# Gram matrix block-transposed in two parts, tail transposes moved ahead, two w_lo pieces on GpSimd

## The diff under test

The block transpose of the Gram matrix is cut at field 9: VectorE turns fields 0 to 8 first, copies one rectangle of 9 x 13 pairs from them (the first tail tile needs nothing else), and turns fields 9 to 25 later, ahead of piece 27, with the other copies behind it. The rectangle of 13 x 13 becomes one of 9 x 13 and one of 4 x 13. On VectorE the last two Gram groups and the first part of the transpose move from ahead of piece 26 to ahead of piece 25. TensorE's transpose of the first tail tile moves from ahead of piece 26 to ahead of piece 25, and that of the third from ahead of piece 27 to ahead of piece 28. The w_lo of pieces 26 and 28 (128 x 1024 each) goes from VectorE to GpSimd, which has nothing else to do by then, with a semaphore of its own.

```diff
 TENSOR_STEPS = sorted([(0, "T", 0)] + [(n, "P", g) for g, n in enumerate(PAIRS_AT)] +
                       [(22, "G", 0), (22, "G", 1), (23, "G", 2), (23, "G", 3),
-                       (26, "X", 0), (27, "X", 1), (27, "X", 2)], key=lambda step: step[0])
+                       (25, "X", 0), (27, "X", 1), (28, "X", 2)], key=lambda step: step[0])
...
-                      [(23, "G", 0), (24, "G", 1), (26, "G", 2), (26, "G", 3), (26, "S", 0), (26, "R", 0),
-                       (26, "X", 0), (28, "X", 1), (29, "X", 2)], key=lambda step: step[0])
+                      [(23, "G", 0), (24, "G", 1), (25, "G", 2), (25, "G", 3), (25, "S", 0),
+                       (26, "X", 0), (27, "S", 1), (28, "X", 1), (29, "X", 2)], key=lambda step: step[0])
...
+POOL_LOW = [26, 28]
+SPLIT_AT = 9
...
-    return [(0, 13, [(13, 1, 0), (13, 0, 1)]),
+    return [(0, 13, [(SPLIT_AT, 1, 0), (13, 0, 1)]),
+            (SPLIT_AT, 13, [(13 - SPLIT_AT, 1, 0), (13, 0, 1)]),
...
         def low_made(engine, n):
-            engine.wait_ge(w_lo_done, split_so_far(n))
+            by_pool = sum(m <= n for m in POOL_LOW)
+            if n in POOL_LOW:
+                engine.wait_ge(w_lo_pool, by_pool)
+            else:
+                engine.wait_ge(w_lo_done, split_so_far(n) - by_pool)
...
+            for n in POOL_LOW:
+                high_made(pool, n)
+                low_w(nc.gpsimd, n).then_inc(w_lo_pool, 1)
...
             def split_w(n):
-                if PIECES[n][0] == 0:
+                if PIECES[n][0] == 0 or n in POOL_LOW:
                     return
...
-            def turn_gram(_):
-                dve.wait_ge(gram_act, SETS)
-                dve.wait_ge(gram_dve, SETS)
-                nc.vector.transpose(square[:].rearrange("p (j i) -> p j i", i=QUAD),
-                                    gram[:].rearrange("p m j -> p j m")).then_inc(turned, 1)
-                dve.wait_ge(turned, 1)
-
-                dve.wait_ge(dense_in, 16)
-                for n in range(picks_before(0)):
-                    pick(n)
-
-            def pick_rest(_):
-                for n in range(picks_before(0), len(pair_blocks())):
-                    pick(n)
+            def turn_gram(half):
+                if half == 0:
+                    dve.wait_ge(gram_act, SETS)
+                    dve.wait_ge(gram_dve, SETS)
+                fields = slice(0, SPLIT_AT) if half == 0 else slice(SPLIT_AT, FIELDS)
+                nc.vector.transpose(square[:, QUAD * fields.start:QUAD * fields.stop].rearrange("p (j i) -> p j i",
+                                                                                                i=QUAD),
+                                    gram[:, :, fields].rearrange("p m j -> p j m")).then_inc(turned, 1)
+                dve.wait_ge(turned, half + 1)
+
+                if half == 0:
+                    dve.wait_ge(dense_in, 16)
+                first = picks_before(0)
+                for n in range(first) if half == 0 else range(first, len(pair_blocks())):
+                    pick(n)
```

More of the change, by code:

```diff
@@ L198, in build_program @@
         w_lo_done = sem("w_lo_done")
+        w_lo_pool = sem("w_lo_pool")
         w_used = sem("w_used")
@@ L583, in _ @@
             nc.vector.memset(tail[:, DENSE:DENSE + 1], 1.0)
-            in_order(VECTOR_STEPS, {"D": turn_group, "L": low_group, "G": read_pairs, "S": turn_gram, "R": pick_rest,
+            in_order(VECTOR_STEPS, {"D": turn_group, "L": low_group, "G": read_pairs, "S": turn_gram,
                                     "X": low_tail, "W": split_w})
```

## The computation

```python
z     = emb_tables[field_idx[None, :], x_sparse].reshape(B, 26 * 64)     # 26 gathered rows of 64 each
gram  = einsum('bik,bjk->bij', sparse_embed, sparse_embed)               # 26 x 26 for each row of the batch
inner = gram[:, iu, ju]                                                  # its 325 pairs above the diagonal
dnn_in = concatenate([x_dense, z, inner], axis=-1)                       # 13 + 1664 + 325 = 2002
h   = relu(dnn_in @ w1 + b1)                                             # w1: 2002 x 2002
out = sigmoid(h @ w2 + b2)
```

## Baseline

| what | us |
|---|---|
| time, median of 3 runs | 85.23 (83.51 to 85.47) |
| time of the profiled execution | 84.45 |
| its span, slowest core (core 5) | 82.6 |
| spans of the 8 cores | 79.7 to 82.6 |
| TensorE busy in the span | 67.8 (82%) |
| VectorE busy | 53.2 (64%) |
| ScalarE busy | 41.6 (50%) |
| GpSimd busy | 28.7 (35%) |

### One profiled run, no edit

How to read it: one execution, slowest core, us unless ns; L and a number is a source line. 1 busy time by engine, 2 the same in 40 slices (tenths; PEclk the granted TensorE clock), 3 DMA queues, 4 the chain that set the end, 5 groups by cost and what they waited for, 6 DMA issues and landing times.

```text
span 82.6 us, 898 instructions; the slowest of 8 cores (79.7 to 82.6 us)
## 1 busy us (share of the span) xinstructions
PE 67.8 (82%) x284; PEld 47.0 (57%) x284; DVE 53.2 (64%) x100; ACT 41.6 (50%) x69; POOL 28.7 (35%) x31
## 2 busy tenths in 40 slices
PE   0599739930599999999999839999998986899990
PEld 0243124400478888888886426875977853658860
DVE  5910007327690877867764866665879999879970
ACT  6000036054744284385578199478699605397001
POOL 0087736246883478088787600000000000000000
PEclk9999995697556999999999996599999999999999
DMA  0796999878999888997999899968799866920000
GB/s 6 83 286 168 358 275 190 270 256 265 210 220 233 270 143 295 310 248 250 322 248 202 290 314 333 292 157 337 186 257 367 331 107 186 380 112 0 0 0 0
DMA packets 6040, 18.09 MB, mean 219 GB/s; under 512 B 1267, under 2 KB 1364, under 8 KB 6036
## 3 DMA queue, kind: packets, MB, share of 16 engines
q1 hardware_dynamic: 5204, 17.19, 68.8%
q0 software_dynamic: 832, 0.85, 7.2%
HBM read 18.04 MB, written 0.00 MB: 218 GB/s over the span
## 4 chain that ended last, share of the span: by engine, by line
DMA 49%; DVE 24%; ACT 10%; issue 5%; POOL 4%; PE 4%; SPq 1%; ACTq 0%; DVEq 0%
DMA w_raw<-w 33%; DVE w_lo L265 14%; DMA z<-emb,idx 9%; DMA by_row<-w 6%; ACT w_hi L431 5%; POOL z L322 4%; DVE weighed L575 3%; DVE gram L535 3%; ACT by_row L456 2%; DVE square L555 2%; PE sums L390 2%; PE side L359 1%; ACT x_hi L442 1%; DVE x_turned L521 1%; PE side L417 1%
## 5 line engine op out<-in xcount | busy, mean ns | idle before, releaser
L265 DVE TENSOR_TENSOR w_lo<-w_raw,w_hi 128x1024 fp32r<-128x1024 f32 (+3 forms) x32 | 35.6, 1135 | 23.9 <-ACT w_hi L431 23.9
L431 ACT CAST w_hi<-w_raw 128x1024 fp32r<-128x1024 f32 (+3 forms) x32 | 30.5, 978 | 9.0 <-DMA w_raw<-w 9.0
L322 POOL DMA_INDIRECT z<-emb,idx x24 | 26.0, 1084 | 14.2 <-DMA w_raw<-w 9.6
L390 PE MATMUL sums<-w_hi,x_hi 128*128 128x512 f32 (+3 forms) x60 | 21.6, 437 | 6.3 <-ACT x_hi L442 4.3
L390 PE MATMUL sums<-w_lo,x_hi 128*128 128x512 f32 (+3 forms) x60 | 20.4, 418 | 0.4 <-DVE w_lo L265 0.3
L390 PE MATMUL sums<-w_hi,x_lo 128*128 128x512 f32 (+3 forms) x60 | 20.0, 411 | 0.0
L390 PEld LDWEIGHTS sums<-w_hi,x_hi 128*128 128x128 f32 (+1 forms) x60 | 11.0, 203 | 10.1 <-ACT x_hi L442 5.1
L390 PEld LDWEIGHTS sums<-w_lo,x_hi 128*128 128x128 f32 (+1 forms) x60 | 11.8, 204 | 4.7 <-DVE w_lo L265 2.5
L390 PEld LDWEIGHTS sums<-w_hi,x_lo 128*128 128x128 f32 (+1 forms) x60 | 12.2, 203 | 2.6
L412 PE MATMUL sums<-ident 128*128 128x512 f32 x8 | 6.7, 1014 | 3.1 <-DVE ident L507 3.1
L442 ACT CAST x_hi<-x_turned 128x128 fp32r<-128x128 f32 x12 | 3.0, 295 | 9.3 <-DVE x_turned L521 9.3
(11 more groups left out here) (34 smaller groups left out, 28.9 us busy)
## 6 DMA issues: line engine op xcount, KB each, us to landing
w_raw<-w SPq DMA_DIRECT2D x14, 512.0 KB, 6.1
w_raw<-w SPq DMA_DIRECT2D x14, 489.0 KB, 6.0
w2b<-w SPq DMA_DIRECT2D x1, 1001.0 KB, 5.9
w_raw<-w SPq DMA_DIRECT2D x3, 192.0 KB, 3.9
by_row<-w SPq DMA_DIRECT2D x1, 512.0 KB, 5.2
by_row<-w SPq DMA_DIRECT2D x1, 489.0 KB, 7.9
z<-emb,idx POOLq DMA_INDIRECT x24, 5.7
w_raw<-w SPq DMA_DIRECT2D x1, 174.8 KB, 3.9
```

Of the source, the lines that this page charges most:

```text
L265: return compute.tensor_tensor(w_lo[0:rows_of(k), split_slot(k), columns(n)], w_raw[0:rows_of(k), raw_slot(k), columns(n)], w_hi[0:rows_of ...
L322: pool.indirect_dma_start(out=z[:, g, m, :], out_offset=None, in_=emb, in_offset=bass.IndirectOffsetOnAxis(ap=idx[:, at:at + 1], axis=0), ...
L390: last = nc.tensor.matmul(sums[c][:, 0:WIDTH[c]], x[0:rows, k - 1, :], w[0:rows, split_slot(k), COL[c]:COL[c] + WIDTH[c]], start=False, st ...
L431: nc.scalar.copy(w_hi[0:rows_of(k), split_slot(k), columns(n)], w_raw[0:rows_of(k), raw_slot(k), columns(n)]).then_inc(w_hi_done, 1)
```

## Measured

Slower: a run takes 1.3% more time than it did.

The changed kernel took 85.04 us (median of 4 runs, 84.80 to 85.72), the kernel before 84.43 us in the same comparison (4 runs, 83.51 to 85.47). The ratio is 1.0127, with a 95% interval of 1.0064 to 1.0189: a little slower. So the change brought nothing that can be measured safely, where 0.8 us less was forecast. In some executions the cores of one or both dies show a lower granted clock and the time is some per cent longer; ratios and intervals leave those out, while medians hold every run.

What follows compares the result with a forecast made beforehand. No engine is full in the tail; VectorE has the longest chain, TensorE waits for it, and VectorE sets the end. VectorE's w_lo and second layer ending about 0.7 us sooner gave about -0.8 of 85.23: 84.4 us, between 82.9 and 85.6.

Steps and rivals of the forecast that it cites:

- The first tail tile is ready before TensorE asks for it: Kernel's tail: split transpose (first part 0.63 us) and rectangle ahead of w_lo 25 make the tile ready near 66.2, not 68.5.
- That takes about 1.4 us of waiting from TensorE: Kernel's tail: the first tail tile being ready early was to take about 1.4 us of waiting from TensorE.
- GpSimd needs about 2.4 us a piece: GpSimd's w_lo subtraction: estimated 2.4 us, the middle between at least 1.19 us and 3.6 us from its memset rate.
- w_hi of piece 28 starts 1.3 us sooner: ScalarE in the tail: w_hi of piece 28 was to start near 70.4 us, where it had started at 71.75.
- VectorE, rid of piece 28, ends its w_lo 0.7 us sooner, and with it the second layer: End of the tail: without piece 28's subtraction VectorE ends its w_lo about 0.7 us sooner, and the second layer too.
- The way to a slower kernel: Tail: GpSimd at 3.6 us or slowed by VectorE; TensorE stalls 0.9 us longer, time 86.0; over 2% slower 0.08.

Runs made afterwards that it cites:

- the moves alone: Changed kernel with w_lo of pieces 26 and 28 given back to VectorE; 83.27 us against 83.64 before, one execution each.
- GpSimd's share alone: Kernel before with only w_lo of pieces 26 and 28 moved to GpSimd, VectorE's order as before; ratio 0.9926 (0.9835 to 1.0017).

## Afterwards

### Why the forecast gain did not come

The forecast was 84.4 us, 0.8 us less than the 85.23 us measured till then. Measured were 85.04 us against 84.43 us before, ratio 1.0127 (1.0064 to 1.0189), and in a repeat 0.9975 (0.9901 to 1.0049). That 85.04 us lies inside the stated 82.9 to 85.6 us is luck: the range was built around a gain that did not come.

**Main cause.** GpSimd's subtraction for w_lo of piece 26 and VectorE's for piece 25 overlapped, and VectorE's stood still: 2.68 us instead of 1.17, ending 1.03 us after GpSimd's. With GpSimd only writing zeros for piece 26 (which leaves that piece's correction out of the result), VectorE's took 1.17 us and the tail (from VectorE's w_lo of piece 23 to the sigmoid, on cores at full clock) was 19.17 us, against 20.67 in the changed kernel and 20.45 before. The collision costs 1.50 us of tail; without it the tail was 1.28 us shorter than before. Not every core could have had that: in the run with zeros two cores then waited 0.84 and 1.61 us for the load of w2b, which the second layer needs.

The Trainium skill's "SBUF — State Buffer", section "Who interferes with whom", says that a VectorE instruction with two SBUF inputs contends with a GpSimd instruction that reads SBUF, not with one that only writes, and that whichever begins later waits. The traces agree: 2.68 us beside the subtraction; 1.18 us beside a memset begun 0.01 us earlier that lasted 0.44 us (kernel before, core 2); and VectorE, begun later, was the one that waited. No run has the two subtractions begin in the other order.

The steps of the prediction:

- *The first tail tile is ready before TensorE asks for it.* Right for the matmuls: it was transposed at +6.06 us from the start of the tail without the old 0.73 us wait, and the wait for its x_hi went too. Its weight load still stood 0.31 us for the pair copy. The first part of the block transpose took 0.76 us, not 0.63, as the two parts together take longer than the one did (2.02 against 1.86 us on core 0).
- *That takes about 1.4 us of waiting from TensorE.* The two waits that it names come to 1.16 us: 0.73 before the first tail tile's transpose, and 0.43 of the weight load for the w_lo product of piece 28, which did not go but grew to 0.91. The 1.4 fits three waits of the matmuls that the trace before has on core 0: 0.75 for that transpose, 0.35 for its x_hi and 0.25 for w_lo of piece 26. Those were taken, and given back at once: TensorE waited 1.37 us for w_lo of piece 25. This is the step that failed: the forecast priced VectorE's subtraction and GpSimd's each as if alone, and VectorE's took 1.51 us more beside GpSimd's.
- *GpSimd needs about 2.4 us a piece.* Near enough: 2.43 us for piece 26 and 2.00 for piece 28. The Trainium skill's "GPSIMD Engine Reference", section 3.1, gives 1.96 times VectorE's time for a two-input addition of 2,048 elements. Against VectorE's 1.22 us for the same 128x1024 the traces give 2.0 and 1.6 times.
- *w_hi of piece 28 starts 1.3 us sooner.* It started at +11.07 us against +11.47 before, 0.4 us sooner: it waits for the second tail tile, whose pair copies on VectorE and whose place on TensorE both come behind w_lo of piece 25. So GpSimd's w_lo of piece 28 was ready at +14.20 us against VectorE's +13.78 before, 0.4 us later where 0.25 sooner was forecast, and TensorE waited 0.48 us for it. In the run with zeros that w_hi started at +9.59.
- *VectorE, rid of piece 28, ends its w_lo 0.7 us sooner, and with it the second layer.* It ended 0.2 us later. The forecast of 0.8 us rests on this 0.7, for which it gives no working. VectorE did set the end, as said, on the cores at full clock, but its last five w_lo started at +14.09 against +13.89, because the third tail tile came late through the delayed w_lo of piece 27. Off its list went 2.4 us of work and on came 1.5 us of standing still, at a place where everything behind had to wait.
- *The way to a slower kernel.* It was named the wrong way round: GpSimd slowed by VectorE. VectorE was slowed by GpSimd, whose own 2.43 us stayed the same when it was held back until VectorE had finished piece 25.

Taken apart, the moves alone gave a tail of 20.25 us (-0.20), GpSimd's share alone 20.49 (+0.04), both together 20.67 (+0.22). Together they are worse than the sum, since the new order brings w_lo of piece 25 to the time when GpSimd works on piece 26; in the old order VectorE did its block transpose there, which keeps its 1.84 us beside GpSimd. Holding GpSimd back until piece 25 was done gave 20.33, as TensorE then waited 0.94 us for GpSimd, a pair copy stood still beside it, and VectorE's w_lo of piece 29 still met GpSimd's piece 28 (1.44 us instead of 1.18).

What stays open: 0.22 us of tail is 0.3% of the time, while the first comparison says 0.6 to 1.9%. No stage of the traces shows the rest, the program ahead of the tail is the same, and the repeat does not show it either.

### What to carry to other kernels

Before moving an elementwise operation to GpSimd, list what VectorE does in the same stretch: a two-operand subtraction in SBUF there lost 1.5 us beside GpSimd's, while a block transpose and an operation with one operand in PSUM lost nothing. The place to try is where VectorE is busy with the latter kind, or where the piece of VectorE's that will stand still is off the critical path; that it pays there isn't shown, since the two pieces moved alone left the tail 0.04 us longer, one of them beside the block transpose and the other against a subtraction again. And price a change from a marker inside the kernel when cores reach the stage 3 us apart: here a tail known to 0.04 us showed what runs with 1 us of spread could not.

### What the runs showed of the hardware

- A VectorE subtraction of 128x978, both operands in SBUF, that began with 0.27 us or more of GpSimd's subtraction still to run ended 1.03 to 1.04 us after it, whatever the overlap: 2.68 us long for piece 25 in the changed kernel, 2.01 for piece 29 with the two pieces moved alone, 1.44 for piece 29 with GpSimd held back. Begun with 0.09 to 0.13 us to run, it took 1.18 us, and alone 1.17.
- GpSimd's subtraction took 2.43 us for piece 26 and 2.00 us for piece 28 wherever it did both (2.42 to 2.45 and 1.99 to 2.00), the same shape each time; in the run with zeros for piece 26, the one for piece 28 still took 1.99. What makes the first slower isn't shown.
- Not every VectorE instruction stands still beside GpSimd's subtraction. x_lo of a tail tile, one operand in PSUM and one in SBUF, kept its 0.29 us. Of the pair copies, the one of 9 x 13 elements kept its time (277 ns beside GpSimd, 274 without), while the 4 x 13 one stood: with GpSimd held back it took 1,081 ns, in the changed kernel 189. Instructions of VectorE by shape (busy us, mean ns, idle before), core 0, first held back, then changed:

```profile
L565 DVE COPY tail<-square 128x52 f32<-128x52 f32 x1 | 1.1, 1081 | 0.0
```

```profile
L563 DVE COPY tail<-square 128x52 f32<-128x52 f32 x1 | 0.2, 189 | 0.0
```

The Trainium skill's "VectorE: DVE Perf Modes", section "Mode 2×_2P — use both read ports for one tensor", asks for an outermost dimension that is even, or odd and equal in source and destination, for the mode that takes both ports. 4 is even; 9 is odd, and equal on both sides as the kernel writes the copy, though its destination is one run of 117 elements. So whether that condition is what separates the two copies isn't shown, and no run here tried other sizes.
